# Router stage: layer norm and router weights in one product over the turned x

### Which function is being tuned?

```python
def _layernorm(x, axis=-1, eps=1e-05):
    m = jnp.mean(x, axis=axis, keepdims=True)
    v = jnp.var(x, axis=axis, keepdims=True)
    return (x - m) / jnp.sqrt(v + eps)

def rmsnorm(x, w):
    return x * jax.lax.rsqrt(jnp.mean(x * x, axis=-1, keepdims=True) + EPS) * w

x = s.reshape(B * T, -1)                # s: the layer norm of x
h = rmsnorm(x @ W_in.T, in_norm_w)
logits = h @ Wr.T                       # 8 experts
_, idx = jax.lax.top_k(logits + expert_bias, TOP_K)
...                                     # softmax of the two, the experts' products, mixing
```

### What does the change do?

`w_in` is made free of column means once (`w_all`, first 128 columns), so that its product with the raw x equals the product with the centred x; eight more columns hold that matrix times the norm weight and the router weights. The division by the deviation is left out, since the RMS norm that follows divides it out again; its epsilon enters through `eps_here`, RMS_EPS times (variance + LN_EPS). Each group is now turned from x itself, multiplied with `w_all` (136 columns), and h and the logits are scaled together. GpSimd has no work in the stage. The loops of TensorE, ScalarE and VectorE have new orders and lags.

```diff
@@ -37,6 +37,7 @@
 BACK = 4
 OUT_ROWS = TOP * TILES * P
 SCATTER_LAG = 7
+WIDE_IN = P + EXPERTS
 
 
 def wait(engine, semaphore, value):
@@ -136,6 +137,7 @@
         slot_of = sb("slot_of", [P, TILES, EXPERTS])
         scratch = sb("route_scratch", [P, TILES, EXPERTS])
 
+        w_all, w_turned = sb("w_all", [P, WIDE_IN]), sb("w_turned", [P, P])
         wide = sb("wide", [P, BACK * TOP * QUAD * ROW])
         beats = wide[:, 0:TILES * EXPERTS * EXPERTS // 2].bitcast(BF16).rearrange("p (t a b) -> p t a b", a=EXPERTS, b=EXPERTS)
         over = wide[:, 0:EXPERTS * TILES].rearrange("p (e t) -> p e t", e=EXPERTS)
@@ -169,6 +171,7 @@
         ln_t = sb("ln_t", [P, 2, QUAD * P])
         squares = sb("squares", [P, 2, QUAD, P])
         scaled_first = sb("scaled_first", [P, 2, QUAD, P])
+        eps_here, mean_sq = sb("eps_here", [P, 4, QUAD]), sb("mean_sq", [P, 2, QUAD])
         sumsq, rms, rrms = sb("sumsq", [P, 2, QUAD]), sb("rms", [P, 2, QUAD]), sb("rrms", [P, 2, QUAD])
         h = sb("h", [P, 2, QUAD, P])
         h_t = sb("h_t", [P, 2, QUAD * P])
@@ -214,15 +217,16 @@
         out_tok = d["out"].rearrange("(t p) m -> p t m", p=P)
 
 
-        bn_done, stats_done, std_ready, rstd_done = sem("bn_done"), sem("stats_done"), sem("std_ready"), sem("rstd_done")
-        normed, ln_turned, ln_t_ready, h_product = sem("normed"), sem("ln_turned"), sem("ln_t_ready"), sem("h_product")
-        sumsq_done, rms_ready, rrms_done, h_scaled = sem("sumsq_done"), sem("rms_ready"), sem("rrms_done"), sem("h_scaled")
+        folded = sem("folded")
+        bn_done, stats_done, added_eps = sem("bn_done"), sem("stats_done"), sem("added_eps")
+        x_turned, x_t_ready, h_product = sem("x_turned"), sem("x_t_ready"), sem("h_product")
+        sumsq_done, with_eps, rms_ready, rrms_done, h_scaled = (
+            sem("sumsq_done"), sem("with_eps"), sem("rms_ready"), sem("rrms_done"), sem("h_scaled"))
         h_stored = [sem("h_stored0"), sem("h_stored1")]
-        h_turned, h_t_ready, logits_done, logits_kept = sem("h_turned"), sem("h_t_ready"), sem("logits_done"), sem("logits_kept")
 
         route_step, route_act, route_exp, route_pe = sem("route_step"), sem("route_act"), sem("route_exp"), sem("route_pe")
         hot_ready, hot_used, distance_ready = sem("hot_ready"), sem("hot_used"), sem("distance_ready")
-        act_rows, centred, first_scaled = sem("act_rows"), sem("centred"), sem("first_scaled")
+        act_rows, first_scaled = sem("act_rows"), sem("first_scaled")
 
         gathered = [sem(f"gathered{k}") for k in range(4)]
         scattered = [sem(f"scattered{k}") for k in range(4)]
@@ -327,37 +331,37 @@
                 off = layer * GROUPS
 
 
-                def turn_ln(i, u):
-                    pe.wait_ge(normed, off + i + 1)
-                    wait(pe, ln_t_ready, off + i - 1)
+                def turn_x(i, u):
+                    if layer == 0 and i in X_PIECES:
+                        pe.wait_ge(x_loaded[X_PIECES.index(i)], 16)
+                    wait(pe, x_t_ready, off + i - 1)
                     for k in range(QUAD):
-                        last = pe.transpose(psum[:, u, k * P:(k + 1) * P], ln[:, u, k, :], ident[:, :])
-                    last.then_inc(ln_turned, 1)
+                        last = pe.transpose(psum[:, u, k * P:(k + 1) * P], x[:, i * QUAD + k, :], ident[:, :])
+                    last.then_inc(x_turned, 1)
 
                 def product_in(i, u):
-                    pe.wait_ge(ln_t_ready, off + i + 1)
+                    if layer == 0 and i == 0:
+                        pe.wait_ge(folded, 6)
+                    pe.wait_ge(x_t_ready, off + i + 1)
                     wait(pe, h_scaled, off + i - 1)
                     for k in range(QUAD):
-                        last = pe.matmul(psum[:, 2 + u, k * P:(k + 1) * P], ln_t[:, u, k * P:(k + 1) * P], w_in[:, :],
+                        a = (k % 2) * WIDE_IN
+                        last = pe.matmul(psum[:, 2 + 2 * u + k // 2, a:a + WIDE_IN], ln_t[:, u, k * P:(k + 1) * P], w_all[:, :],
                                          start=True, stop=True)
                     last.then_inc(h_product, 1)
 
-                def turn_h(i, u):
-                    pe.wait_ge(h_scaled, off + i + 1)
-                    wait(pe, h_t_ready, off + i - 1)
-                    for k in range(QUAD):
-                        last = pe.transpose(psum[:, 4 + u, k * P:(k + 1) * P], h[:, u, k, :], ident[:, :])
-                    last.then_inc(h_turned, 1)
-
-                def router(i, u):
-                    pe.wait_ge(h_t_ready, off + i + 1)
-                    wait(pe, logits_kept, off + i - 1)
-                    for k in range(QUAD):
-                        last = pe.matmul(psum[:, 6 + u, k * EXPERTS:(k + 1) * EXPERTS], h_t[:, u, k * P:(k + 1) * P],
-                                         wr[:, :], start=True, stop=True)
-                    last.then_inc(logits_done, 1)
-
-                staggered(pe, GROUPS, 2, [(3, turn_ln), (6, turn_h), (4, product_in), (7, router)])
+                if layer == 0:
+
+                    pe.matmul(psum[:, 6, 0:P], ones[:, :], w_in[:, :], start=True, stop=True).then_inc(folded, 1)
+                    pe.wait_ge(folded, 2)
+                    pe.transpose(psum[:, 7, 0:P], w_all[:, 0:P], ident[:, :]).then_inc(folded, 1)
+                    pe.wait_ge(folded, 4)
+                    pe.matmul(psum[:, 6, 0:EXPERTS], w_turned[:, :], wr[:, :], start=True, stop=True).then_inc(folded, 1)
+                for t in range(GROUPS + 1):
+                    if t < GROUPS:
+                        turn_x(t, t % 2)
+                    if t >= 1:
+                        product_in(t - 1, (t - 1) % 2)
                 end_stage(pe, stage)
 
 
@@ -513,33 +517,27 @@
             def ffn(layer, stage):
                 off = layer * GROUPS
 
-                def root_variance(i, u):
-                    act_e.wait_ge(stats_done, off + i + 1)
-                    wait(act_e, normed, off + i - 1)
-                    act_e.activation(std[:, u, :], mean_var[:, u, :, 1], ACT.Sqrt, bias=eps_ln[:, 0:1]).then_inc(std_ready, 1)
-
-                def keep_ln_t(i, u):
-                    act_e.wait_ge(ln_turned, off + i + 1)
+                def keep_x_t(i, u):
+                    act_e.wait_ge(x_turned, off + i + 1)
                     wait(act_e, h_product, off + i - 1)
-                    act_e.activation(ln_t[:, u, :], psum[:, u, :], ACT.Copy).then_inc(ln_t_ready, 1)
+                    act_e.activation(ln_t[:, u, :], psum[:, u, :], ACT.Copy).then_inc(x_t_ready, 1)
 
                 def square_h(i, u):
                     act_e.wait_ge(h_product, off + i + 1)
-                    wait(act_e, h_scaled, off + i - 1)
+                    wait(act_e, with_eps, off + i - 1)
                     for k in range(QUAD):
-                        last = act_e.activation(squares[:, u, k, :], psum[:, 2 + u, k * P:(k + 1) * P], ACT.Square,
+                        a = (k % 2) * WIDE_IN
+                        last = act_e.activation(squares[:, u, k, :], psum[:, 2 + 2 * u + k // 2, a:a + P], ACT.Square,
                                                 accum_out=sumsq[:, u, k:k + 1])
                     last.then_inc(sumsq_done, 1)
-                    act_e.wait_ge(sumsq_done, off + i + 1)
-                    act_e.activation(rms[:, u, :], sumsq[:, u, :], ACT.Sqrt, scale=1.0 / P, bias=eps_rms[:, 0:1]).then_inc(rms_ready, 1)
-
-                def keep_h_t(i, u):
-                    act_e.wait_ge(h_turned, off + i + 1)
-                    wait(act_e, logits_done, off + i - 1)
-                    act_e.activation(h_t[:, u, :], psum[:, 4 + u, :], ACT.Copy, scale=in_norm[:, 0:1]).then_inc(h_t_ready, 1)
+
+                def root(i, u):
+                    act_e.wait_ge(with_eps, off + i + 1)
+                    wait(act_e, rrms_done, off + i - 1)
+                    act_e.activation(rms[:, u, :], mean_sq[:, u, :], ACT.Sqrt).then_inc(rms_ready, 1)
 
                 load_table(ACT.Sqrt)
-                staggered(act_e, GROUPS, 2, [(3, keep_ln_t), (6, keep_h_t), (4, square_h), (0, root_variance)])
+                staggered(act_e, GROUPS, 2, [(0, keep_x_t), (2, root), (1, square_h)])
                 end_stage(act_e, stage)
 
 
@@ -694,17 +692,6 @@
 
             def ffn(layer, stage):
                 off = layer * GROUPS
-
-                def normalise(i, u):
-                    pool.wait_ge(rstd_done, off + i + 1)
-                    wait(pool, ln_turned, off + i - 1)
-                    pool.tensor_tensor(ln[:, u, :, :], x[:, bass.ds(i * QUAD, QUAD), :],
-                                       mean_var[:, u, :, 0:1].broadcast_to([P, QUAD, P]), ALU.subtract).then_inc(centred, 1)
-                    pool.wait_ge(centred, off + i + 1)
-                    pool.tensor_tensor(ln[:, u, :, :], ln[:, u, :, :],
-                                       rstd[:, u, :].unsqueeze(2).broadcast_to([P, QUAD, P]), ALU.mult).then_inc(normed, 1)
-
```

(62 more changed lines are left out.)

### What did one profiled run look like?

How to read it: one execution, slowest core, us unless ns; L and a number is a source line. 1 busy time by engine, 2 the same in 40 slices (tenths; PEclk the granted TensorE clock), 3 DMA queues, 4 the chain that set the end, 5 groups by cost and what they waited for, 6 DMA issues and landing times. The chain is left out here.

```text
span 1605.4 us, 35777 instructions
## 1 busy us (share of the span) xinstructions
PE 1293.8 (81%) x9368; PEld 1127.5 (70%) x9369; DVE 1028.7 (64%) x2892; ACT 866.9 (54%) x2779; POOL 935.7 (58%) x973
## 2 busy tenths in 40 slices
PE   5724999999999936888888766824999999999936
PEld 4712999999999825455555445812999999999925
DVE  4698444444444478699999997697444444444478
ACT  4645556555565555544444324745555555555555
POOL 4301677677767521798888655401677767767521
PEclk8855999999999957899999997955999999999967
DMA  7510111111111162000000000300111111111165
GB/s 179 179 51 10 44 45 45 45 45 46 44 42 48 37 164 55 1 2 0 0 0 0 1 1 20 86 1 9 43 47 45 45 45 45 46 42 48 37 161 164
DMA packets 83287, 78.88 MB, mean 49 GB/s; under 512 B 11425, under 2 KB 72481, under 8 KB 82849
## 3 DMA queue, kind: packets, MB, share of 16 engines
q1 hardware_dynamic: 65824, 42.04, 9.3%
q0 software_dynamic: 17408, 36.24, 7.8%
HBM read 47.28 MB, written 30.97 MB: 49 GB/s over the span
## 5 line engine op out<-in xcount | busy, mean ns | idle before, releaser
L1004 DVE TENSOR_TENSOR act_t<-silu,psum 128x512 f32<-128x512 f32 x272 | 187.0, 688 | 298.5 <-ACT silu L596 297.7
L738 POOL DMA_INDIRECT out_dram<-slot_out,scatter_now x272 | 270.0, 993 | 163.9 <-DVE slot_out L1009 77.7
L731 POOL DMA_INDIRECT slot_h<-h_dram,gather_now x272 | 271.5, 998 | 87.4 <-issue 70.2
L406 PE MATMUL psum<-slot_ht,ln 128*128 128x128 f32 x2176 | 300.1, 281 | 10.0 <-DVE ln L999 3.6
L409 PE MATMUL psum<-slot_ht,ln_t 128*128 128x128 f32 x2176 | 289.2, 276 | 0.0
L417 PE MATMUL psum<-w_down,act_t 128*128 x2176 | 287.6, 275 | 1.2 <-DVE act_t L1004 1.2
L406 PEld LDWEIGHTS psum<-slot_ht,ln 128*128 128x128 f32 x2176 | 266.6, 193 | 26.2 <-DVE ln L999 26.0
L409 PEld LDWEIGHTS psum<-slot_ht,ln_t 128*128 128x128 f32 x2176 | 266.7, 193 | 0.0
L417 PEld LDWEIGHTS psum<-w_down,act_t 128*128 128x128 f32 x2176 | 264.8, 192 | 1.6 <-issue 1.6
L596 ACT ACTIVATE silu<-psum 128x512 f32<-128x512 f32 x272 | 161.8, 595 | 171.7 <-PE psum L409 171.7
L999 DVE COPY ln<-w_gate 128x512 f32 x272 | 115.4, 425 | 129.4 <-PE psum L409 125.5
(11 more groups left out here) (182 smaller groups left out, 2178.2 us busy)
## 6 DMA issues: line engine op xcount, KB each, us to landing
wide<-out_dram SPq DMA_DIRECT2D x64, 264.0 KB, 3.2
h_dram<-h SPq DMA_DIRECT2D x32, 256.0 KB, 2.3
slot_h<-h_dram,gather_now POOLq DMA_INDIRECT x272, 2.5
out_dram<-slot_out,scatter_now POOLq DMA_INDIRECT x272, 2.3
out_x<-x SPq DMA_DIRECT2D x16, 256.0 KB, 3.0
w_gate<-in_wg SPq DMA_DIRECT2D x1, 2048.0 KB, 7.8
w_up<-in_wu SPq DMA_DIRECT2D x1, 2048.0 KB, 12.3
w_down<-in_wd SPq DMA_DIRECT2D x1, 2048.0 KB, 16.7
```

What stands on the lines that cost most here:

```text
L406: pe.matmul(psum[:, 1 + u % 2, c * P:(c + 1) * P], gate_now[:, u % 2, c * P:(c + 1) * P], slot_ht[:, u % 2, :], start=True, stop=True)
L731: pool.indirect_dma_start(out=slot_h[:, u % 4, :], out_offset=None, in_=h_dram[:, :], in_offset=bass.IndirectOffsetOnAxis(ap=gather_now[:, ...
L738: pool.indirect_dma_start(out=out_dram[:, :], out_offset=bass.IndirectOffsetOnAxis(ap=scatter_now[:, u:u + 1], axis=0), in_=slot_out[:, u ...
L1004: dve.tensor_tensor(act_t[:, u % 2, :], silu[:, u % 2, :], psum[:, 3 + u % 2, :], ALU.mult).then_inc(act_done, 1)
```

### What were the times without the change?

| | us |
|---|---|
| median of 3 runs (1606.3 to 1613.33) | 1607.11 |
| the profiled execution's own time | 1607.2 |
| its span in the profile | 1605.4 |
| TensorE busy / VectorE busy / ScalarE busy / GpSimd busy | 1293.8 / 1028.7 / 866.9 / 935.7 |
| router stage of the first layer: first statistics / last logits kept (start) | 4.84 / 70.19 |
| router stage of the second layer: first statistics / last logits kept (start) | 984.03 / 1038.00 |

### What was predicted before the run?

TensorE was taken to bound the router stage before the change and VectorE after it. A gain of 1 us in the second layer and nothing in the first summed to about 1 us, giving 1606 us, between 1597 and 1617.

### What happened to the run time?

The edit saved 0.53% of the run time.

| | before | after |
|---|---|---|
| median of ten runs each, us | 1611.45 (1605.45 to 1613.89) | 1600.36 (1596.38 to 1604.44) |
| ratio, 95% interval | | 0.9947 (0.993 to 0.9964) |
| the profiled execution's own time / its span | 1607.2 / 1605.4 | 1602.69 / 1600.9 |

The account below looks back on a forecast made before the run.

Parts of the forecast that it names:

- TensorE is the limit before, and the change halves its work: Second layer's router stage: TensorE busy 13.99 of 14 us, 2.63 us a group, falling to about 1.4 us.
- VectorE takes over: Router stage after the change: VectorE, at 2.1 us a group before, becomes the limit at an estimated 2.8 us a group.
- three hand-overs of VectorE to itself: VectorE's turn in the router stage: waits behind statistics, aggregates and reciprocal, 0.16 us read ahead of the aggregates, counted into 2.8 us.
- Depth: Second router stage: lag falls from eight turns to two; sixteen groups of 2.8 us, start 3, end 4, make 52 against 54.3.
- TensorE's clock takes part back: Second router stage: clock between 0.50 and 0.84 as in output mixing; about 3.3 us a group at 0.50, mixed 3.0.
- The second layer gains 1 us: Second layer's router stage: with the period mixed to 3.0 us a group, the gain left is 1 us.
- The first layer gains nothing: First layer's router stage: scaling waits 9.01 us for the store, until 30.35 us, and starts from the same point; gain nothing.
- the likeliest outcome named: Whole kernel: time within 0.5% of before, chance 0.57, against 0.23 faster and 0.20 slower.

### Why was the prediction right in direction and short in size?

The main cause of the gain is the router stage itself, above all the shorter way of the first group through the engines. In the second layer the stage went from 54.3 us (54.1 in a second trace) to 48.3. Of these 6.0 us, 4.1 come from the start (first statistics to first scaling, 11.1 to 7.0 us), 1.0 from the end (4.3 to 3.3), and 0.8 from the fifteen turns between (38.9 to 38.1). The first layer's stage ended 2.9 us earlier than in one trace of before and 6.0 earlier than in the other. Together that is 8.9 to 11.8 us, and the ratio of 0.9947 says 8.5, with an interval of about 6 to 11. The rest of the kernel differs by some microseconds from trace to trace, so the two need not agree closer than that.

Each half of the change was run alone. The norm fold (x is turned and multiplied without a layer norm ahead of it) by itself shortens the start to 6.8 us, because statistics, root, reciprocal and two GpSimd operations of 1.04 us no longer stand ahead of the turn. But it leaves TensorE its 24 instructions and a full 2.6 us a group, and in the first layer, where TensorE comes out of the store wait at half clock, three groups then take 4.5 to 4.9 us each; the second stage fell to 50.6 us, and the kernel gained nothing (ratio 1.0002, and 1.0026 with the logits copied later in VectorE's turn). The router fold (the logits come out of the same product as h) by itself leaves the start at 11.2 us and brings the period down to 2.38 us; the second stage fell to 50.1. In the second stage the halves together give 6.0 us, less than their sum of 7.9. The probable reason is that the norm fold puts the epsilon and its addition on VectorE, which then sets the period; no run separates this.

The prediction point by point:

- TensorE is the limit before, and the change halves its work: right. After it, TensorE is busy 6.41 of 10 us, in 48 instructions. The prediction passed over ScalarE, which was close behind, busy 13.46 of 14 us before; with the norm folded alone it had room (33.74 of 39 us) and the period stayed at 2.6, so TensorE alone is enough for that.
- VectorE takes over: right, and shown by leaving the statistics out, which took the second stage from 48.8 to 41.5 us, both counted from the end of attention. Its period of 2.8 us was a term too large; 2.54 was measured. It counted three hand-overs of VectorE to itself at 0.16 us each, an idle time read ahead of the aggregates before the change. After it the aggregates start 0.90 us after the statistics, whose own time is 0.87, the next operation 0.41 us after the aggregates, whose time is 0.38, and the scaling 0.27 us after the reciprocal, whose time is 0.17. Before, the aggregates started 1.03 us after the statistics; there the wait (`wait_apart`) has an increment of a second semaphore behind it, and the change puts a plain wait in its place, which is the probable reason and was not tried alone. Over sixteen groups the term was about 4 us too large.
- Depth, the number of turns between a group's first and last step, is what gains, with 3 us for the start and 4 for the end beside sixteen periods: right in kind, and near in size. Sixteen turns of 2.54 us leave 7.7 of the 48.3, 4.4 at the start and 3.3 at the end.
- TensorE's clock takes part back, and the period, mixed from turns at half and at full clock, is 3.0 us: this step failed. It was taken from the last stage of a layer, the mixing back into x, which has the same TensorE work a group and a clock that moves between 0.50 and 0.84. In the second router stage the clock stayed at 1.00 from 994 to 1020 us and fell only for the last turns, where one product took 1.98 us in place of 1.17. The same work a group was spread over about 3.75 us there and 2.54 here. Of the 0.46 us between 3.0 and 2.54, 0.26 is the size of VectorE's sequence and 0.20 the clock; over sixteen groups the two make 7.4 us.
- The second layer gains 1 us: this does not follow from the prediction's own terms. Sixteen groups of 3.0 us with 7 us for start and end come to 55 us, 0.7 more than the 54.3 before. The measured 48.3 is 6.7 us below that sum: 7.4 from the period, less 0.7 that start and end took more.
- The first layer gains nothing, since the scaling waits for the same store: half right. The wait is there and ends at 31.0 us (30.4 before), and with four buffers for h the stage ended 4.7 us earlier still, at 65.1 us. What was missed is what follows the wait. TensorE comes out of it at half clock, 0.50 from 31 to 35 us in both kernels; before, scalings then lay up to 5.0 us apart, after the change at most 3.6. From 35 to 39 us the clock was 0.50 before and 0.95 after. In the second trace of before it was 0.50 until 43 us, and the stage ended at 75.8 us instead of 72.7. All four traces with 24 instructions a group had 0.50 from 35 to 39 us, the four with 12 had 0.61 to 0.96; why the clock rose sooner with the smaller work was not tested.

The time named was 1606 us in a range of 1597 to 1617, and 1600.36 was measured; the likeliest outcome named, no change beyond 0.5%, was missed by a little. That the forecast pointed the right way is partly luck, since its own sum for the second layer came out longer than before.

Attention, which the change does not touch, takes 298.4 and 301.8 us in two traces of the kernel before, and 302 to 305 in those of the changed kernel and its variants. Part of this may be a meeting of two engines: a VectorE division of 0.28 us that starts just behind a GpSimd product of 2.17 us lasts 2.28, 10 to 13 times of 64. The Trainium skill, "SBUF — State Buffer", section "Who interferes with whom", says that a VectorE instruction with two inputs in SBUF, the on-chip memory, contends with a GpSimd instruction that reads SBUF, and that the order in which they are issued decides which one is held up. The traces agree: a division that started 0.05 us ahead of the product took 0.28 us, one that started 0.05 us behind it took 2.28. How often it happens does not by itself give the time: 11 such divisions went with 302.8 us and 12 with 301.8. Whether the changed kernel meets this more often than the one before, or the two traces of before were lucky, stays open. So does why the router fold alone, whose two stages gained 10.4 us against the first trace of before, shows no such gain in its ratio (1.0013, 0.9973 to 1.0054); in its trace 4.6 us more went by between the first router stage and attention, and 6.5 more in attention, in code that is the same.

### What carries over to other kernels?

Where a stage has as few groups as sixteen, add up the way of one group through the engines at the start and the end of the stage beside the period: here 5.1 of 6.0 us were won there while the busiest engine merely changed. Look also at what a full engine does behind a long wait: TensorE came out of one at half clock, and there groups lay up to 5.0 us apart before and 3.6 after, against 2.60 and 2.54 on average in the second layer. When the sum says that another engine takes over, read its period from start to start of the operations in a timeline. An idle time ahead of one operation need not hold for the next kernel: statistics and aggregates lay 1.03 us apart before and 0.90 after.

### What did the runs show that was not expected?

TensorE kept its full clock for 26 us of the second router stage while busy about 60% of the time (4.80 of 8, 4.81 of 8 and 6.41 of 10 us). In the mixing stage of the kernel before the same pattern of four turns and eight passes had a clock of 0.84 in one stretch, busy 8.71 of 15 us, and of 0.50 in the one ahead of it, busy 12.42 of 15. And an order of copies alone was worth 3.3 us of a stage of 54. With only the norm folded and the logits copied at the end of VectorE's turn, the router product stood 0.40 us in every second group; with the copy first it did not.
